# Position data on ScalarE's queue, and the work before attention in another order

**Profile.** One profiled execution on the slowest core, in us unless ns is written; L12 is line 12 of the kernel. 1 busy time (PEld: TensorE's weight loads), 2 busy tenths in 40 slices (PEclk: granted clock), 3 DMA queues, 4 the chain that ended last, 5 costly groups with the idle time before them and its releaser, 6 DMA issues.

```text
span 1029.0 us, 36700 instructions
## 1 busy us (share of the span) xinstructions
PE 898.2 (87%) x12455; PEld 829.4 (81%) x12456; DVE 706.1 (69%) x1796; ACT 629.9 (61%) x1408; POOL 510.1 (50%) x370
## 2 busy tenths in 40 slices
PE   3879999999897199599999999999999999999960
PEld 2667778878796088599998998999989898999960
DVE  1567777777665899667768667686577767766661
ACT  0466655665622110578778778787687868776760
POOL 3011111111100000368777888887888878777772
PEclk7979999999996555599999999999999999999995
DMA  9300000000031210776658556685486757644436
GB/s 240 82 2 2 0 0 0 0 0 0 6 94 69 87 66 2 222 198 133 156 117 213 120 113 170 131 211 115 64 197 140 174 111 179 161 63 66 68 63 217
DMA packets 55588, 104.20 MB, mean 101 GB/s; under 512 B 9652, under 2 KB 33791, under 8 KB 55172
## 3 DMA queue, kind: packets, MB, share of 16 engines
q0 software_dynamic: 30912, 37.57, 21.3%
q1 hardware_dynamic: 23428, 65.37, 20.8%
q10 hardware_dynamic: 1216, 0.84, 0.2%
HBM read 80.55 MB, written 23.20 MB: 101 GB/s over the span
## 4 chain that ended last, share of the span: by engine, by line
PE 53%; DMA 2%; issue 2%; DVE 1%; SPq 0%; POOL 0%; ACT 0%; DVEq 0%; POOLq 0%; ACTq 0%
PE hps L1144 28%; PE ops L1153 22%; PE xps L1128 3%; DMA ysum<-yb_d 1%; DMA raw_set<-in_W 1%; DMA xg<-xrow_d,get_at 1%; DMA yb_d<-part,put_at 0%; DVE ysum L1310 0%; POOL xg L1080 0%; SPq L1070 0%; SPq L543 0%; DVE w2l L1245 0%; ACT w2h L1189 0%; SPq L1038 0%; DVE w1lb L1245 0%
## 5 line engine op out<-in xcount | busy, mean ns | idle before, releaser
L1080 POOL DMA_INDIRECT xg<-xrow_d,get_at x162 | 188.8, 1165 | 163.8 <-DVE get_at L1283 104.6
L1144 PE MATMUL hps<-xT,w1h 128*128 x1836 | 257.3, 220 | 14.2 <-issue 11.9
L1257 DVE TENSOR_TENSOR hidl<-hid,hidh 128x384 f16<-128x384 f32 x306 | 170.5, 557 | 87.5 <-ACT hid L1199 86.0
L1153 PE MATMUL ops<-w2h,hidh 128*128 128x192 f16 x924 | 228.3, 247 | 0.9 <-DVE part L1265 0.9
L1153 PE MATMUL ops<-w2h,hidl 128*128 128x192 f16 x924 | 228.0, 247 | 0.0
L1153 PE MATMUL ops<-w2l,hidh 128*128 128x192 f16 x924 | 227.8, 247 | 0.0
L1144 PE MATMUL hps<-xT,w1lb 66*128 x918 | 204.9, 223 | 0.0
L1144 PE MATMUL hps<-xT,w1hr 128*128 x918 | 202.7, 221 | 0.0
L1144 PE MATMUL hps<-xT,w1l 128*128 x918 | 201.0, 219 | 0.0
L1198 ACT ACTIVATE hidh<-hps 128x384 f16<-128x384 f32 x306 | 150.5, 492 | 73.5 <-PE ops L1153 69.9
L1144 PEld LDWEIGHTS hps<-xT,w1h 128*128 128x128 f16 x1836 | 152.5, 99 | 23.6 <-issue 22.1
(11 more groups left out here) (210 smaller groups left out, 1883.1 us busy)
## 6 DMA issues: line engine op xcount, KB each, us to landing
raw_set<-in_W SPq DMA_DIRECT2D x25, 576.0 KB, 5.0
raw_set<-in_W SPq DMA_DIRECT2D x25, 384.0 KB, 4.0
raw1r_set<-in_W SPq DMA_DIRECT2D x50, 192.0 KB
raw<-in_W SPq DMA_DIRECT2D x9, 576.0 KB
arena<-in_xpT SPq DMA_DIRECT2D x9, 384.0 KB, 22.7
raw<-in_W SPq DMA_DIRECT2D x9, 384.0 KB
raw1r<-in_W SPq DMA_DIRECT2D x18, 192.0 KB
xg<-xrow_d,get_at POOLq DMA_INDIRECT x162
```

The lines of the kernel that those rows point to most:

```text
L1080: pool.indirect_dma_start(xg[:, XROW * r:XROW * r + XROW], None, d["xrow"][:, :], bass.IndirectOffsetOnAxis(ap=get_at[:, r:r + 1], axis=0) ...
L1144: mm = nc.tensor.matmul(o, w, x, start=(k == 0), stop=(k == len(terms) - 1))
L1153: mm = nc.tensor.matmul(ops[:, 0:D], a[i][:, col], w[q][:, wcol], start=(i == 0 and c == 0 and a is hidh and w is w2h), stop=(i == 1 and c ...
L1257: nc.vector.tensor_tensor(hidl[i][:, :], hid[i][:, :], hidh[i][:, :], ALU.subtract).then_inc(s_hl[i], 1)
```

**Timings so far.**

| what | us |
|---|---|
| median of three runs | 1029.9 |
| profiled execution, span in the trace | 1030.86, 1029.0 |
| patch tile 0: first product starts | 6.25 |
| start of one patch tile to the next, once steady (29.79 to 32.46) | 2.67 |
| six products of tile 1, and of a later tile | 4.21, 2.22 |
| variance of the first four word tiles ready | 26.45 |
| table load ahead of the first root | 1.28 |
| split of the q and k weights, high parts (ScalarE) | 1.48 + 1.47 |
| split of the q and k weights, low parts (VectorE) | 1.75 + 1.74 |
| DMA share, 0 to 20 and 20 to 30 us | 0.88, 0.99 |

**Computes.**

```python
# x: 32 images (3 x 96 x 96); x_txt: 32 x 32 word numbers
h = einsum('bnf,ef->bne', patches(x), proj_w) + proj_b + pos_emb   # 36 patches of 768 -> 192
h = concatenate([h, weight[x_txt]], axis=1)                        # 68 rows a sequence
h = h + attention(layernorm(h))      # 12 heads of 64; q, k, v from 192 columns
h = h + experts(layernorm(h))        # 4 groups x 8 experts, top 2 and top 4
```

**Modification.** Position and bias come as two small arrays issued by ScalarE instead of three issued by SyncE among the patches. Each tile holds four positions of every sequence; a token now selects one of four rows of that tile's `pos`, so `where` is one 5 x 128 matrix for all tiles. TensorE waits for both before its first product, makes seven tiles, transposes the first word group, makes tile 7, transposes the second, makes tile 8 and transposes the rest. ScalarE takes patch copies in smaller portions between the roots, and splits the weights of q and k before the copies of tiles 5 to 8. The last norm group (tiles 4 to 8) becomes two, of three and two tiles.

```diff
-        where = sb("where", [S_IMG + 1, IMG_TILES * P])
-        pos = sb("pos", [S_IMG + 1, D])
+        where = sb("where", [SG + 1, P])
+        pos = sb("pos", [SG + 1, IMG_TILES, D])
...
-        LN_ORDER = ((IMG_TILES, IMG_TILES + 4), (IMG_TILES + 4, NT), (0, 4), (4, IMG_TILES))
+        LN_ORDER = ((IMG_TILES, IMG_TILES + 4), (IMG_TILES + 4, NT), (0, 4), (4, 7), (7, IMG_TILES))
...
-                if t == 0:
-                    sp.dma_start(where[:, :], io["where"][:, :]).then_inc(s_pos, 16)
-                    sp.dma_start(pos[0:S_IMG, :], io["L0_tok_pos_emb"][:, :]).then_inc(s_pos, 16)
-                    sp.dma_start(pos[S_IMG:S_IMG + 1, :], io["L0_tok_proj_b"].unsqueeze(0)).then_inc(s_pos, 16)
...
+            def embed(t):
                 pe.wait_ge(s_patch[t], 16)
...
-                if t == 0:
-                    pe.wait_ge(s_pos, 48)
-                nc.tensor.matmul(out, where[:, P * t:P * t + P], pos[:, :], start=False, stop=True).then_inc(s_pe, 1)
+                nc.tensor.matmul(out, where[:, :], pos[:, t, :], start=False, stop=True).then_inc(s_pe, 1)
+
+            def transpose_rows(k):
+                for g in LN_GROUPS[k]:
...
+            pe.wait_ge(s_pw, 16)
+            pe.wait_ge(s_pos, 32)
+            for t in range(7):
+                embed(t)
             pe.wait_ge(s_id16, 16)
...
+            transpose_rows(0)
+            embed(7)
+            transpose_rows(1)
+            embed(8)
+            for k in range(2, len(LN_ORDER)):
+                transpose_rows(k)
...
+            act.dma_start(where[:, :], io["where"][:, :]).then_inc(s_pos, 16)
+            act.dma_start(pos[:, :, :], io["pos"][:, :, :]).then_inc(s_pos, 16)
             act.wait_ge(s_pad, 1)
-            copy_patches(0, 4)
+            copy_patches(0, 3)
             take_root(nc, act, 0, LN_ORDER, mv, eps, rstd, s_var, s_std)
             high_halves(0)
-            copy_patches(4, 6)
+            copy_patches(3, 4)
             take_root(nc, act, 1, LN_ORDER, mv, eps, rstd, s_var, s_std)
             high_halves(1)
-            copy_patches(6, IMG_TILES)
+            copy_patches(4, 5)
             take_root(nc, act, 2, LN_ORDER, mv, eps, rstd, s_var, s_std)
             high_halves(2)
             split_high(0, QK_COLS)
+            copy_patches(5, 7)
             copy_columns(0)
+            copy_patches(7, 8)
+            copy_columns(1)
             take_root(nc, act, 3, LN_ORDER, mv, eps, rstd, s_var, s_std)
-            copy_columns(1)
             high_halves(3)
+            copy_patches(8, IMG_TILES)
             copy_columns(2)
+            take_root(nc, act, 4, LN_ORDER, mv, eps, rstd, s_var, s_std)
             copy_columns(3)
+            high_halves(4)
+            copy_columns(4)
             split_high(1, V_COLS)
```

More of the change, by code:

```diff
@@ L210, in _ @@
         def _(pe):
-            pe.wait_ge(s_pw, 16)
-            for t in range(IMG_TILES):
+            def embed(t):
                 pe.wait_ge(s_patch[t], 16)
@@ L218, in _ @@
                     nc.tensor.matmul(out, xp[:, t, k, :], pw[:, k, :], start=(k == 0), stop=False)
-                if t == 0:
-                    pe.wait_ge(s_pos, 48)
-                nc.tensor.matmul(out, where[:, P * t:P * t + P], pos[:, :], start=False, stop=True).then_inc(s_pe, 1)
-            pe.wait_ge(s_id16, 16)
[L223 to L232, removed]
+                nc.tensor.matmul(out, where[:, :], pos[:, t, :], start=False, stop=True).then_inc(s_pe, 1)
+            def transpose_rows(k):
+                for g in LN_GROUPS[k]:
+                    t0, n = TG[g]
+                    pe.wait_ge(s_x16, g + 1)
+                    if g >= 2:
+                        pe.wait_ge(s_tev, g - 1)
+                    for j in range(n):
+                        for c in range(3):
+                            o = P * (n * c + j)
+                            tr = nc.tensor.transpose(tbank[g % 2][:, o:o + P], x16[:, t0 + j, P * c:P * c + P],
+                                                     ident16[:, :])
+                    tr.then_inc(s_tp, 1)
+            pe.wait_ge(s_pw, 16)
+            pe.wait_ge(s_pos, 32)
+            for t in range(7):
+                embed(t)
+            pe.wait_ge(s_id16, 16)
+            transpose_rows(0)
[4 more added lines that the diff above has]
+                transpose_rows(k)
             pe.wait_ge(s_wl, 2)
@@ L1327 @@
         "xpT": patches.reshape(KF, P, IMG_TILES, SG, B).transpose(2, 1, 0, 4, 3).reshape(IMG_TILES, P, KF, P),
-        "where": np.concatenate([np.tile(np.eye(S_IMG).reshape(S_IMG, IMG_TILES, 1, SG), (1, 1, B, 1)).reshape(S_IMG, S_IMG * B),
-                                 np.ones((1, S_IMG * B))]).astype(np.float32),
+        "where": np.concatenate([np.tile(np.eye(SG), (1, B)), np.ones((1, P))]).astype(np.float32),
+        "pos": np.concatenate([a(L0_tok_pos_emb).reshape(IMG_TILES, SG, D).transpose(1, 0, 2),
+                               np.tile(a(L0_tok_proj_b), (1, IMG_TILES, 1))]),
         "pwT": a(L0_tok_proj_w).T.reshape(KF, P, D).transpose(1, 0, 2),
@@ L1332 @@
         "wqkv": np.concatenate([a(L0_attn_w_q), a(L0_attn_w_k), a(L0_attn_w_v)], axis=1),
-        "L0_tok_proj_b": a(L0_tok_proj_b), "L0_tok_pos_emb": a(L0_tok_pos_emb), "L0_txt_weight": a(L0_txt_weight),
+        "L0_txt_weight": a(L0_txt_weight),
         "L0_attn_w_o": a(L0_attn_w_o), "L0_attn_b_o": a(L0_attn_b_o),
```

**Effect.** New time over old: 0.9955, so close to no change.

The kernel after takes 1025.34 us (median of six runs, 1022.33 to 1027.36), the kernel before 1030.53 us in the same set of runs. The ratio is 0.9955 with a 95% interval of 0.9935 to 0.9975: faster by 4.6 us, between 2.6 and 6.7 (ratio times 1030.53).

What follows compares the result with a forecast made beforehand. Bound first by loads, then by an ordered chain through ScalarE and VectorE. The third root gains 10 us, but late product 8 leaves the first projection 4 us earlier, passed on unchanged: 1025.6 us, range 1022.6 to 1028.4.

Steps and rivals of the forecast that it cites:

- The stall goes: TensorE at patch tile 0: the 10.08 us wait for position data disappears, so products run from about 7 us.
- The data shrink and leave the queue: Position loads ahead of attention: smaller and off the patches' queue, they take away TensorE's 10.08 us wait.
- The first root near 28 us: ScalarE's first norm root: waits for the words alone, variance ready at 26.45, and runs 6 us earlier than 34.20.
- The third root near 36 us: ScalarE's third norm root: comes 10 us earlier than 46.11, at about 3.9 us per norm group.
- twice 3.9: Norm chain between first and third root: one norm group costs about 3.9 us, read from 34.20 to 38.11.
- product 8 waits behind the transposes: TensorE's patch product 8: behind two groups of transposes whose banks the split frees, it runs near 45 to 49.
- the split ahead of the copies as a hold on both engines: Weight split before the last patch copies: holds ScalarE about 2.9 us and VectorE 3.4 us.
- a shorter tail: Work after patch product 8: shorter because only two tiles are left to normalize, about 9 us from 49.
- A first projection near 57 us: Start of the first projection: 4 us earlier than 61.13, or 6 if the words land sooner.
- about 9 us of tail from 49: From patch product 8 to the first projection: copies, norm, halves, transpose, copy and gather take about 9 us.
- Attention and experts pass it on unchanged: Later phases, attention and experts: the 4 us lead at the first projection should reach the end unchanged.
- The way to the other side: Slower case, chance 0.04: freed patch stream delays the word gather some 5 us, shifting the norm chain; about 1031 us.

**Why the prediction was right on the time, and where its steps failed.**

The main cause of the gain is that the position data no longer hold back TensorE and the patches. With the position data alone made small and issued by ScalarE, in the old order, the kernel took 1018.65 us (ratio to the kernel before 0.9884) and the first projection came 12.30 us earlier than before (48.83 us against 61.13). With the new order alone, and the old position arrays, the kernel took 1030.24 us (ratio 0.9998). The whole change lies between the two, at 1025.34 us and a projection at 55.74, because its new order gives back 5.7 us of the stretch from VectorE's first work on the word rows to the first projection (31.9 us against 26.2 in the old order).

**The stall goes, and products run from about 7 us, at 2.67 us a tile.** Right: the first product starts at 6.87 us and the position product follows without a wait, where TensorE stood 10.08 us before. Two details were missing. The second tile's six products took 4.00 us, not the 2.22 of a steady tile. And before the change the patches were late as well: TensorE waited for the second tile until 22.40 us, 1.22 us more, after the position data were there.

**The data shrink and leave the queue, and both were taken together as the cause.** Only the first counts in these runs. With the small arrays issued on the old queue, in the old place, the kernel took 1017.95 us (ratio 0.9885), as on ScalarE's queue, and TensorE found them ready. The prediction didn't ask which of the two it was. The Trainium skill, page "DMA: Bandwidth & Descriptors", section "Issuing engines are not separate DMA queues", says that transfers issued from several engines run on the same DMA engines, and that the second issuer only saves issue time; these two times agree with it.

**The first root near 28 us, released by the words alone.** Right in kind, high by 0.8 us: it ran at 27.24. The sum had put the table load of 1.28 us behind the variance; it ran at 19.47, ahead of the wait for it. The words landing 0.76 us later took part of this back.

**The third root near 36 us.** It ran at 34.42: the way from the first to the third root took 7.18 us (3.30 and 3.88) where twice 3.9 had been counted. The 3.91 us read from the kernel before held 1.05 us in which ScalarE waited for a patch product.

**What doesn't reach the end: product 8 waits behind the transposes, and the tail of the work hangs on it.** Its time was nearly right: it ran from 42.75 to 47.18 us, where 45 to 49 had been forecast. That it holds the tail was the step that failed. With products 7 and 8 made ahead of the transposes, product 8 ended at 34.96 us and the stretch stayed at 31.9 us. What holds the tail is the order on the two engines that normalize. ScalarE makes the copies of patches 5 and 6 behind the weight split, and VectorE stands 3.85 us for them; then the fourth and the fifth group go through root, normalization and halves one behind the other. The copies of patches 5 to 8 put behind the split, with four groups, lengthened the stretch from 26.2 to 30.6 us. Five groups, with their order on ScalarE and the copies ahead of the split, lengthened it to 29.3; there VectorE still stood 1.11 us for copies, so this is not the fifth group alone. The prediction had named the split ahead of the copies as a hold on both engines, but not charged it with a wait, and it had credited the smaller last group with a shorter tail. With the fifth group and its order the stretch was longer in both pairs of runs (29.3 us against 26.2, and 31.9 against 30.6).

**A first projection near 57 us, 4 us earlier, or 6 if the words land sooner.** It came at 55.74, 5.39 us earlier, with the words landing later. The sum as it was written, about 9 us of tail from 49, gives 58 and not 57. From the end of product 8 to the projection 8.56 us went by, but as product 8 holds nothing in this stretch, that agreement is luck. The third root, 1.6 us earlier than forecast, is the likely reason for the earlier projection; no run shows it by itself.

**Attention and experts pass it on unchanged.** Nearly: in the two profiled executions the lead is 5.39 us at the first projection, 4.4 at the first transpose of the experts (419.0 us against 423.4) and 3.6 at the end (spans of 1025.4 and 1029.0 us). Over all runs it is 4.6, between 2.6 and 6.7. Runs of this one kernel differ by 5 us, so the loss of 1.8 us in this one pair of executions stays unexplained.

**The way to the other side, a word gather 5 us later,** didn't happen. The words landed between 22.2 and 23.9 us in every kernel, with the old position arrays and with the new.

So the time of 1025.6 us that was forecast came out by a right start and, behind it, in part by luck: what was given back had the right size (6.3 us between the third root and the projection, where 6 had been forecast), for a reason that was wrong in its main part. A reader who had trusted it would have moved product 8 and gained nothing in the stretch. Whether the whole kernel gains by that move stays open (1022.39 us against 1025.34, with intervals that touch).

**What to carry to other kernels.**

Look at the smallest loads first: here three arrays of less than 200 KB together, with 37, 36 and 1 rows, held back transfers of 384 KB each, and making them small was worth 12 us on either queue. When a stall is removed, first try it with the old order: an order that was made for the stalled kernel may still be the better one once the stall is gone. In an engine's queue, put the short copies on which another engine waits (4 copies, 0.97 us together) ahead of long work that is due later (a weight split of 2.95 us): the other order cost 4.4 us of the stretch here. And measure a split of the last norm group by itself: here it came with a stretch that was longer by 1.3 or 3.1 us.

**What the runs showed of the hardware that was not expected.**

A table load can run well ahead of the instruction that needs it: in the kernel after it stands at 19.47 us and the root waits for its variance until 27.24, so the load costs the chain nothing. In the kernel before it stood at 32.90 us, between a patch copy and the root at 34.20, long after the variance was ready at 26.45, and there it held the root for its 1.28 us.

The three old position transfers move little, 194 KB together, and still the patch tiles behind them on their queue landed 22.7 us (median) after their issue, against 12.3 us with the small arrays in the same place on the same queue.
